# Selecting two expert-table columns per matmul: a contraction over 128 rows with 128 moving columns

### Which function is being tuned?

```python
def kmoe(x_flat, W_router, A, B, scale, bias, d_in1, d_in2, d_out1, d_out2, top_k):
    logits = x_flat @ W_router.T              # 64 experts
    vals, idx = jax.lax.top_k(logits, top_k)  # top_k = 2
    probs = jax.nn.softmax(vals, axis=-1)
    xs = x_flat.reshape(-1, d_in1, d_in2)
    Ag = A[idx]
    Bg = B[idx]
    Y = jnp.einsum('nkoi,nij,nkpj->nkop', Ag, xs, Bg)
    out = jnp.einsum('nkop,nk->nop', Y, probs).reshape(-1, d_out1 * d_out2)
    return out * scale + bias
...
h = kmoe(x_flat, W_up, A_up, B_up, scale_up, bias_up, D1, D2, F1, F2, TOP_K)    # A_up, B_up: 64 x 64 x 32
h = jax.nn.gelu(h, approximate=False)
y = kmoe(h, W_down, A_down, B_down, scale_down, bias_down, F1, F2, D1, D2, TOP_K)  # A_down, B_down: 64 x 32 x 64
```

### What does the change do?

The table is laid out anew: rows 0 to 63 hold the even output columns of all experts, rows 64 to 127 the odd ones, and the two layers stand side by side. The one-hot matrix gets twice the columns: the first half is nonzero in rows 0 to 63, the second half in rows 64 to 127. One matmul then selects two output columns, with 128 moving columns instead of 64; the layout in PSUM and the copies to `wx` are the same. To make the wider one-hot matrix, `hot` gets zeros on both sides, `turned_hot` makes four matmuls with 128-column weights where it made two with 64-column weights, and VectorE copies 128 x 256 elements instead of 64 x 128. The shape of the table load is the same in bytes.

```diff
-        tab = sb("tab", [P, F1, E])
+        tab = sb("tab", [P, 2, F1 // 2, E])
...
-        hot = sb("hot", [TOK, 2, E])
-        hot_u = sb("hot_u", [P, 2, 2, TOK])
-        hot_d = sb("hot_d", [P, 2, 2, TOK])
+        hot = sb("hot", [TOK, 2, 3 * E])
+        hot_u = sb("hot_u", [P, 2, 2, 2, TOK])
+        hot_d = sb("hot_d", [P, 2, 2, 2, TOK])
...
-                V.tensor_copy((hot_u, hot_d)[layer][hot_rows, 0].rearrange("p k n -> p (k n)"), hot_ps).then_inc(hot_in, 1)
+                V.tensor_copy((hot_u, hot_d)[layer][:, 0].rearrange("p a k n -> p (a k n)"), hot_ps).then_inc(hot_in, 1)
...
-                for k in range(2):
-                    ins = mm(ps[:, k * TOK:(k + 1) * TOK], hot[:, k], ident[0:TOK, 0:TOK])
+                for half in range(2):
+                    for k in range(2):
+                        at_ = (half * 2 + k) * TOK
+                        ins = mm(ps[:, at_:at_ + TOK], hot[:, k, (1 - half) * E:(3 - half) * E], ident[0:TOK, 0:TOK])
                 ins.then_inc(s[turned_ps], 1)
...
-                for at_, op in enumerate(ops):
-                    cols = slice(at_ * TOK, (at_ + 1) * TOK)
+                for at_, pair in enumerate(pairs):
+                    cols = slice(at_ * 2 * TOK, (at_ + 1) * 2 * TOK)
                     for n in range(2):
                         tokens_ = slice(n * HALF, (n + 1) * HALF)
                         if layer == 0:
-                            mm(ps[n * F1:n * F1 + D1, cols], tab[:, op, 0:D1], hot_u[:, 1, :, tokens_])
-                            ins = mm(ps[n * F1 + D1:(n + 1) * F1, cols], tab[:, op, D1:], hot_u[:, 0, n])
+                            mm(ps[n * F1:n * F1 + D1, cols], tab[:, 0, pair, 0:D1], hot_u[:, 1, :, :, tokens_])
+                            ins = mm(ps[n * F1 + D1:(n + 1) * F1, cols], tab[:, 0, pair, D1:], hot_u[:, 0, :, n])
                         else:
-                            ins = mm(ps[n * F1:(n + 1) * F1, cols], tab[:, op],
-                                     hot_d[:, 1, :, tokens_] if op < D1 else hot_d[:, 0, n])
+                            ins = mm(ps[n * F1:(n + 1) * F1, cols], tab[:, 1, pair],
+                                     hot_d[:, 1, :, :, tokens_] if pair < D1 // 2 else hot_d[:, 0, :, n])
...
-                    choose(j, 0, g, range(g * SLOTS, (g + 1) * SLOTS))
+                    choose(j, 0, g, range(g * SLOTS // 2, (g + 1) * SLOTS // 2))
```

More of the change, by code:

```diff
@@ L294, in _ @@
                 sp.dma_start(dst, src).then_inc(s["weights"], 16)
-            sp.dma_start(tab[:], expert_tables).then_inc(s["tables"], 16)
+            sp.dma_start(tab[:].rearrange("p a o c -> p (a o c)"), expert_tables).then_inc(s["tables"], 16)
             for t in range(2):
@@ L585, in _, with top2 @@
             dve.wait_ge(s["selfs"], 12)
-            def top2(step, i, layer, logits, hot_rows, hot_ps):
+            def top2(step, i, layer, logits, hot_ps):
                 hot_made, hot_turned, hot_in, diff = (s[n] for n in (
@@ L596, in top2 @@
                 step(V.tensor_copy(topf[:], topi[:, 0:2]))
-                V.tensor_tensor(hot[:], experts[:].unsqueeze(1).to_broadcast([TOK, 2, E]),
+                V.tensor_tensor(hot[:, :, E:2 * E], experts[:].unsqueeze(1).to_broadcast([TOK, 2, E]),
                                 topf[:].unsqueeze(2).to_broadcast([TOK, 2, E]), ALU.is_equal).then_inc(hot_made, 1)
@@ L600, in top2, with weighted @@
                 dve.wait_ge(hot_turned, i * 2 + 1)
-                V.tensor_copy((hot_u, hot_d)[layer][hot_rows, 0].rearrange("p k n -> p (k n)"), hot_ps).then_inc(hot_in, 1)
-            def weighted(step, i, layer, hot_rows, hot_ps):
+                V.tensor_copy((hot_u, hot_d)[layer][:, 0].rearrange("p a k n -> p (a k n)"), hot_ps).then_inc(hot_in, 1)
+            def weighted(step, i, layer, hot_ps):
                 pexp, probs, scale, hot_turned, hot_in = (
@@ L611, in weighted @@
                 step(V.tensor_scalar(pr[:, 4:6], pr[:, 4:6], scale[0:TOK, 0:1], None, ALU.mult))
-                V.tensor_tensor(hot[:], hot[:], pr[:, 4:6].unsqueeze(2).to_broadcast([TOK, 2, E]), ALU.mult)\
+                V.tensor_tensor(hot[:, :, E:2 * E], hot[:, :, E:2 * E], pr[:, 4:6].unsqueeze(2).to_broadcast([TOK, 2, E]), ALU.mult)\
                     .then_inc(probs, 1)
                 dve.wait_ge(hot_turned, i * 2 + 2)
-                V.tensor_copy((hot_u, hot_d)[layer][hot_rows, 1].rearrange("p k n -> p (k n)"), hot_ps).then_inc(hot_in, 1)
+                V.tensor_copy((hot_u, hot_d)[layer][:, 1].rearrange("p a k n -> p (a k n)"), hot_ps).then_inc(hot_in, 1)
             def reduce_angle(step, ang_, k_):
@@ L657, in first_norm @@
                 if first:
-                    for whole in (sel[:], xs[:, 0], hot_u[E:], hot_d[0:E], fdec[:]):
+                    for whole in (sel[:], xs[:, 0], hot[:], fdec[:]):
                         V.memset(whole, 0.0).then_inc(s["zeros"], 1)
@@ L662, in first_norm @@
                         .then_inc(s["zeros"], 1)
-                    dve.wait_ge(s["zeros"], 9)
+                    dve.wait_ge(s["zeros"], 8)
                     dve.wait_ge(s["weights"], 16 * 9)
@@ L938, in up_router @@
                 dve.wait_ge(s["lg_ps"], i + 1)
-                top2(step, i, 0, bank[3][0:TOK, 0:E], slice(0, E), bank[1][0:E, 128:128 + 2 * TOK])
-                weighted(step, i, 0, slice(0, E), bank[1][0:E, 256:256 + 2 * TOK])
+                top2(step, i, 0, bank[3][0:TOK, 0:E], bank[1][:, 0:4 * TOK])
+                weighted(step, i, 0, bank[1][:, 4 * TOK:])
                 step.done()
@@ L945, in down_router @@
                 dve.wait_ge(s["lgd_ps"], j + 1)
-                top2(step, j, 1, bank[4][0:TOK, 0:E], slice(E, 2 * E), bank[5][E:2 * E, 0:2 * TOK])
-                weighted(step, j, 1, slice(E, 2 * E), bank[5][E:2 * E, 128:128 + 2 * TOK])
+                top2(step, j, 1, bank[4][0:TOK, 0:E], bank[5][:, 0:4 * TOK])
+                weighted(step, j, 1, bank[5][:, 4 * TOK:])
                 step.done()
@@ L1163, in turned_hot, with choose @@
                 apart(pe)
-                for k in range(2):
-                    ins = mm(ps[:, k * TOK:(k + 1) * TOK], hot[:, k], ident[0:TOK, 0:TOK])
+                for half in range(2):
+                    for k in range(2):
+                        at_ = (half * 2 + k) * TOK
+                        ins = mm(ps[:, at_:at_ + TOK], hot[:, k, (1 - half) * E:(3 - half) * E], ident[0:TOK, 0:TOK])
                 ins.then_inc(s[turned_ps], 1)
-            def choose(j, layer, g, ops):
+            def choose(j, layer, g, pairs):
                 ps = bank[SEL_BANKS[layer][g % 4]]
@@ L1243, in down_choose @@
             def down_choose(j):
-                turned_hot(j + 1, "dn_hot", "dn_hot_ps", bank[5][E:2 * E])
+                turned_hot(j + 1, "dn_hot", "dn_hot_ps", bank[5][:, 0:4 * TOK])
                 pe.wait_ge(s["dn_hot_in"], j * 2 + 1)
@@ L1248, in down_choose @@
                     if n == 2:
-                        turned_hot(j + 1, "dprobs", "dn_hot_ps", bank[5][E:2 * E, 2 * TOK:])
+                        turned_hot(j + 1, "dprobs", "dn_hot_ps", bank[5][:, 4 * TOK:])
                     if n == 3:
@@ L1252, in down_choose @@
                         apart(pe)
-                    choose(j, 1, n, range(g * SLOTS, (g + 1) * SLOTS))
+                    choose(j, 1, n, range(g * SLOTS // 2, (g + 1) * SLOTS // 2))
             def down_first(j, g):
@@ L1333, in one_pass @@
                     up_router(i)
-                    turned_hot(i + 1, "up_hot", "up_hot_ps", bank[1][0:E, 128:128 + 2 * TOK])
-                    turned_hot(i + 1, "probs", "up_hot_ps", bank[1][0:E, 256:256 + 2 * TOK])
+                    turned_hot(i + 1, "up_hot", "up_hot_ps", bank[1][:, 0:4 * TOK])
+                    turned_hot(i + 1, "probs", "up_hot_ps", bank[1][:, 4 * TOK:])
             passes(pe, one_pass)
@@ L1382, in laid_out @@
         "expert_tables": np.concatenate([
-            np.concatenate([g["L0_ffn_A_up"], g["L0_ffn_B_up"]], 2),
-            np.concatenate([g["L0_ffn_A_down"], g["L0_ffn_B_down"]], 1)], 0),
+            np.concatenate(pair, axis).reshape(E, F1 // 2, 2, E).transpose(2, 0, 1, 3).reshape(P, F1 // 2 * E)
+            for pair, axis in (((g["L0_ffn_A_up"], g["L0_ffn_B_up"]), 2), ((g["L0_ffn_A_down"], g["L0_ffn_B_down"]), 1))], 1),
         "w_down": g["L0_ffn_W_down"].reshape(E, F1, F2).transpose(1, 2, 0),
```

### What does the profiler show before the change?

One profiled execution on the slowest core, in us unless ns is written; L12 is line 12 of the kernel. 1 busy time (PEld: TensorE's weight loads), 2 busy tenths in 40 slices (PEclk: granted clock), 3 DMA queues, 4 the chain that ended last, 5 costly groups with the idle time before them and its releaser, 6 DMA issues.

```text
span 1120.1 us, 39412 instructions
## 1 busy us (share of the span) xinstructions
PE 801.2 (72%) x18256; PEld 635.1 (57%) x18256; DVE 556.4 (50%) x1371; ACT 363.6 (32%) x512; POOL 36.4 (3%) x56
## 2 busy tenths in 40 slices
PE   4156787768877778758778588775888677866676
PEld 2135557555666457555666456664566655756555
DVE  5872556537554376535645374543836346652000
ACT  3200554015520374006530155202552044600333
POOL 1000000010000000000000100001000000000000
PEclk9565889758976699758986678766788576985788
DMA  6101010021000210020100210002100021001100
GB/s 192 35 1 38 12 40 4 2 58 30 12 4 5 54 40 4 2 48 12 41 4 2 58 36 7 4 1 57 40 3 4 1 58 40 4 3 36 25 2 12
DMA packets 71098, 28.85 MB, mean 26 GB/s; under 512 B 53345, under 2 KB 66321, under 8 KB 70673
## 3 DMA queue, kind: packets, MB, share of 16 engines
q1 hardware_dynamic: 70928, 26.28, 10.3%
HBM read 11.59 MB, written 6.29 MB: 16 GB/s over the span
## 4 chain that ended last, share of the span: by engine, by line
PE 59%; DVE 15%; issue 12%; ACT 11%; POOL 2%; DMA 0%; DVEq 0%; ACTq 0%; SPq 0%; POOLq 0%
PE bank L1006 57%; ACT wx L497 5%; PE bank L1014 2%; ACT t L506 2%; DVE arena L860 1%; DVE x L925 1%; DVE xn L934 1%; ACT L519 1%; POOL rstd L407 1%; POOL rstd L411 1%; DVE stats L626 1%; DVE cv L701 1%; DVE arena L772 1%; DVE tmp L913 1%; ACT hs L519 1%
## 5 line engine op out<-in xcount | busy, mean ns | idle before, releaser
L497 ACT ACTIVATE wx<-bank 128x512 f32<-128x512 f32 x128 | 125.4, 1095 | 73.4 <-PE bank L1006 73.4
L1006 PE MATMUL bank<-arena 64*32 64x64 f32 (+2 forms) x1792 | 71.3, 313 | 59.5 <-issue 38.0
L1006 PEld LDWEIGHTS bank<-arena 64*32 64x32 f32 (+2 forms) x1792 | 60.4, 175 | 70.9 <-issue 69.6
L483 ACT ACTIVATE arena<-arena 128x512 f32<-128x512 f32 x16 | 10.1, 630 | 262.6 <-DVE arena L914 262.6
L1006 PEld LDWEIGHTS bank<-wx,t 128*32 128x32 f32 (+1 forms) x2048 | 58.4, 152 | 55.9 <-issue 55.6
L1006 PE MATMUL bank<-hot_u,tab 128*32 128x64 f32 x4096 | 76.6, 243 | 18.2 <-issue 13.6
L1006 PEld LDWEIGHTS bank<-hot_u,tab 128*32 128x32 f32 x4096 | 72.4, 126 | 26.8 <-issue 26.8
L506 ACT ACTIVATE t<-bank,im_row 128x512 f32<-128x512 f32 x64 | 40.4, 682 | 101.2 <-PE bank L1006 101.2
L1006 PE MATMUL bank<-wx,t 128*32 128x32 f32 (+1 forms) x2048 | 65.5, 242 | 9.9 <-issue 4.3
L1006 PE MATMUL bank<-wx,xh 32*64 32x64 f32 x2048 | 48.7, 257 | 29.9 <-ACT t L506 15.4
L1006 PE MATMUL bank<-hot_d,tab 128*64 128x64 f32 x2048 | 66.1, 228 | 3.8 <-DVE hot_d L601 3.8
(11 more groups left out here) (191 smaller groups left out, 1150.2 us busy)
## 6 DMA issues: line engine op xcount, KB each, us to landing
arena<-cv SPq DMA_DIRECT2D x128, 64.0 KB, 2.0
xin<-in_L_attn_x SPq DMA_DIRECT2D x9, 256.0 KB, 3.1
tab<-in_expert_tables SPq DMA_DIRECT2D x1, 2048.0 KB, 8.1
wdn<-in_w_down SPq DMA_DIRECT2D x2, 1024.0 KB, 14.6
x_scratch<-x SPq DMA_DIRECT2D x8, 256.0 KB, 2.4
x_scratch<-xn SPq DMA_DIRECT2D x8, 256.0 KB, 2.3
xh<-x_scratch SPq DMA_DIRECT2D x16, 128.0 KB, 3.1
res<-x_scratch SPq DMA_DIRECT2D x32, 64.0 KB, 2.3
```

The source lines that it names most:

```text
L497: A.activation(wx[:, :, g * SLOTS:(g + 1) * SLOTS].rearrange("p n o -> p o n"), bank[SEL_BANKS[layer][n % 4]][:].rearrange("p (o n) -> p o ...
L1006: return T.matmul(o, l, r, start=start, stop=stop)
```

### How fast was the old version?

| what | before |
|---|---|
| median of 3 runs (lowest to highest) | 1113.92 us (1106.5 to 1126.54) |
| profiled execution, and its span | 1121.8 us, 1120.1 us |
| mean granted TensorE clock | 0.759 |
| busy: TensorE / weight loads / VectorE / ScalarE | 801.2 / 635.1 / 556.4 / 363.6 us |
| up selection (`hot_u,tab`): TensorE busy, records | 76.6 us, 4096 |
| down selection (`hot_d,tab`): TensorE busy, records | 66.1 us, 2048 |
| ScalarE copies of selected banks (L497) | 125.4 us in 128, 1095 ns each |
| chain that ended last | TensorE 59%, VectorE 15%, issue 12%, ScalarE 11% |

### What did the forecast say?

TensorE was taken to carry the chain, with selection near its column floor. Per pass 1.8 us gained less 1.4 lost gave 0.4 us, some 3 us over 8 passes: 1110 us, 8 times in 10 between 1090 and 1125.

### Faster or slower?

New time over old: 1.0236, so slower.

The changed kernel took 1144.91 us (median of 4 runs, 1137.45 to 1149.84) against 1118.51 us for the kernel before (4 runs, 1106.5 to 1126.54). The ratio is 1.0236, with a 95% interval of 1.0186 to 1.0287, so about 26 us were lost, 3.3 us in each of the 8 passes. That the kernel is slower is clear of the noise; whether by more than 2% the interval leaves open.

The account below looks back on a forecast made before the run.

Parts of the forecast that it names:

- The moving columns bind the selection: Up and down selection on TensorE: within a tenth or so of its column floor, and the change moves the same columns.
- The cost of the turn: Eight records instead of four on the chain: 0.4 us added twice in the up layer, 0.2 us once in the down.
- My slow case: No gain arrives, 128-column weights double the turn, 2 us per pass added, 1130 us; slower by over 2% given 0.07.
- The copies: The 0.29 us copy handles twice the columns: 0.14 us more, three times per pass, 0.4 us lost.
- The gains: Up groups 0 to 3: roughly 0.4 us of matmul time and a 0.59 us issue gap, 1.0 us gained per pass.
- Groups 4 to 7 of the up layer: Up selection, later groups: no gain, because ScalarE's four copies end that stage.
- the selection to gain 0.3 us: Down selection: ScalarE's six copies run back to back for 5.73 us, so only the first two groups count, 0.3 us.
- Issue gaps: The 0.59 us gap in up groups 0 to 3 goes; fewer instructions may shorten later gaps by an estimated 0.5 us.

### Why was the prediction wrong?

I predicted 1110 us, no real change, and the kernel came out 2.4% slower, outside the range. The main cause: the change pays for the wide one-hot matrix with a turn whose stationary operand has 128 columns instead of 64, in twice as many matmuls. The turn is the small group of matmuls that transposes the one-hot matrix; there are two per layer and pass. It grew from 0.66 to 1.94 us twice per pass in the up layer and from 0.41 or 0.44 to 1.07 or 1.10 us twice in the down layer. The up turns lie fully on the chain of work that ended last. The kernel before with nothing changed but this turn was slower by a ratio of 1.0248 (interval 1.0146 to 1.035; medians 1152.72 and 1122.33 us), and the changed kernel with its turn written in 64-column pieces took 1120.58 us, the same as before (ratio 1.0003, interval 0.9942 to 1.0064).

**The moving columns bind the selection: right.** I had said that the selection was within a tenth of what its moving columns ask for, and that the change moves the same columns. Selection took 74.9 and 66.8 us with half the records, against 76.6 and 66.1 us. Down selection at full clock was 30.3 ns per record of 64 moving columns; afterwards 96 records of 128 took 5.46 us, 57 ns each, or 28.4 ns for 64 columns, 6% less.

**The cost of the turn: the step that failed.** I gave the turn 0.4 us more in the up layer and 0.2 us once in the down layer, 1.0 us per pass. It measured 1.28 us more twice, and 0.66 us twice: 3.9 us. I counted the doubled records at their old price and took the doubled width of the weights as free. The traces show that a record of 64 moving columns steps by 107 ns with 64-column weights and by 213 ns with 128-column weights at a granted clock of 0.50, and by 58 and 111 ns at 1.00. The second down turn, which I had left out, costs as much as the first: with the wide turn alone the down selection that holds it took 10.13 us at full clock instead of about 9.46. My slow case had named the doubling by 128-column weights, but with 2 us more per pass and 1130 us in all, which is also too low: the turns alone cost 3.9 us. With the number of matmuls kept at the old one and only their weights widened, an up turn took 1.08 us and the kernel was 1.17% slower (interval 0.56 to 1.79%).

The price had been in the trace of the kernel before. Its dt projection has 128-column weights and only four moving columns, and the `ones,arena` matmuls have one moving column (timeline: start us, us, engine, line, operation):

```profile
384.07 1.05 PE L1006 MATMUL bank<-early,xnT 128*128 128x4 f32 x8
...
226.65 3.41 PE L1006 MATMUL bank<-ones,arena 128*128 128x1 f32 x16
```

Behind their first step, the eight records start 111 to 112 ns apart at a granted clock of 1.00 and the sixteen 213 to 214 ns apart at 0.50. That is the step of the wide turn, with a sixteenth of the moving columns or fewer: the weights set it. Doubling 1.05 us for the slower clock gives 2.1 us for an up turn, close to the 1.94 us measured.

The page "TensorE: Matmul & The Clock Gate" of the Trainium skill, section "LDWEIGHTS (loading the stationary operand)", says that loading takes roughly the columns divided by 1.2, in ns, and that the rows contracted do not matter; an estimate from it is 107 ns for 128 columns. The trace agrees at the 2.4 GHz level (a step of 111 ns, with only 64 rows in use as with 128) and shows twice that at the 1.2 GHz level (213 ns), where the measurement decides.

**The copies: right.** I expected VectorE's copy to SBUF of the wider matrix to take 0.14 us more, three times per pass, and 0.28 became 0.42 us. Two in the up layer and the first in the down layer stand ahead of the selection that needs them. The fourth (317.41, below) runs while TensorE selects on, without a gap:

```profile
316.27 1.10 PE L1006 MATMUL bank<-ident,hot 64*128 64x64 f32 x8
...
317.31 5.46 PE L1006 MATMUL bank<-hot_d,tab 128*64 128x128 f32 x96
317.41 0.42 DVE L615 COPY hot_d<-bank 128x256 f32<-128x256 f32 x1 [2.25 <-PE bank L1006]
```

**The gains: smaller than forecast in the up layer.** I expected 1.0 us per pass from the first four groups of eight columns in the up layer, by a tenth less time and a vanished issue gap. Before, two neighbouring records of this stretch started 0.55 to 0.98 us apart in five of the first seven passes, and no such gap is left; but the stretch went only from 5.70 to 5.42 us on average: it ran at a granted clock of 0.60 to 0.66 in the changed kernel and of 0.62 to 0.76 before. Groups 4 to 7 of the up layer gained nothing, as forecast. Their matmuls need 3.43 us instead of 4.88 on average, but the wait behind them rises from 1.96 to 3.34 us, because ScalarE starts its four copies 2.96 us into the stage in both kernels and then ends it:

```profile
406.51 3.69 ACT L497 ACTIVATE wx<-bank 128x512 f32<-128x512 f32 x4
...
410.30 0.93 PE L1006 MATMUL bank<-wx,xh 32*64 32x64 f32 x44 [3.05 <-issue]
```

The row says "issue", but the next matmul starts 0.10 us after the last of these copies (406.51 + 3.69 = 410.20).

In the down layer I expected the selection to gain 0.3 us. The stretch grew instead, but by the turn in it: in five of seven passes it took 9.87 to 9.93 us, where six of seven had taken 9.45 to 9.55, some 0.4 us more with a turn that is 0.66 us longer. The selection itself thus gave back about 0.25 us, and with the turn written in 64-column pieces the stretch took 9.2 to 9.3 us in its four passes at full clock. The mean difference of 0.90 us also holds two passes of the changed kernel at granted clocks of 0.85 and 0.74 (11.51 and 13.03 us), against one at 0.84 (10.92 us) before.

Issue gaps, with the 0.59 us of the first four groups and an estimate of 0.5 us for later ones, were to shrink by 1.1 us per pass. The chain holds 134 us of issue before and 127 us after, 1.0 us less per pass, but with the wide turn alone and the old selection it holds 131 us, so that about half of this may be chance.

### What carries over to other kernels?

A small matmul in a serial chain is priced by its stationary operand too: take the step from any row that has the same weight width and few moving columns, at the clock of the stretch where the new one will stand, and multiply by the count of records. Halving the number of matmuls while doubling the moving columns gains little where the columns were the limit (28.4 ns for 64 columns in place of 30.3), so whatever prepares the wider operand must be nearly free. An operand whose two halves lie in different partitions, with zeros elsewhere, needs no 128-column weights: written as 64-column pieces into two column strips, eight records cost 0.69 us where four had cost 0.66 and eight wide ones 1.94. The zeros stand there from the start, but the copy is then made in two parts, 0.61 us where one of double width took 0.42.

### What did the runs show of the hardware?

- In fp32 the step between matmul records is set by the weight width where the moving operand is short: 213 ns for 128 columns at a granted clock of 0.50, 111 ns at 1.00. At 0.50 this was seen with 64 moving columns and with 1, at 1.00 with 64, 4 and 1. With 64-column weights and 64 moving columns it was 107 and 58 ns; whether the weights or the columns set it there was not tried.
- Matmuls of 64-column weights that alternate between two column strips overlap almost fully: 8 records in 0.69 us against 4 in one strip in 0.66 us, both at a granted clock of 0.50. By the page "TensorEngine Tiling (Array Packing)" of the Trainium skill, section "Key Properties", different tiles can load weights and multiply in parallel; the trace agrees.
- The projections behind the first half of the up selection took 8.2 to 8.3 us in each of the first seven passes of both kernels with 128 moving columns, 14 in all, and 9.8 us or more in 6 of 21 such passes of the three kernels with 64. In one of these six the granted clock over 5 us was 0.74 (383 to 388 us, kernel before), in the changed kernel 1.00 (397.1 to 402.1 us). Whether the closed issue gaps ahead of them or something else raised it was not tried.
